# Two batches in one turn of the loop, in three of four blocks

### Which function is being tuned?

```python
x = L0_attn_x
xn = _layernorm(x, axis=-1)
x = x + _L0_attn_ref(xn, ...) + _L0_ffn_ref(xn, ...)   # decayed attention; rotary attention and experts
xn = _layernorm(x, axis=-1)
x = x + _L1_attn_ref(xn, ...) + _L1_ffn_ref(xn, ...)   # two Mamba layers (scan); attention
xn = _layernorm(x, axis=-1)
x = x + _L2_attn_ref(xn, ...) + _L2_ffn_ref(xn, ...)   # attention with ALiBi; routed experts
xn = _layernorm(x, axis=-1)
x = x + _L3_attn_ref(xn, ...) + _L3_ffn_ref(xn, ...)   # attention with relative positions; one expert per token
return x
```

### What was edited?

In the loops of the first, second and fourth block the count is halved, and the body is written twice in a turn: once for batch `pair * 2`, once for `pair * 2 + 1`. The third block's loop stays as it was. No instruction of a body is changed.

```diff
@@ run(e), for the four compute engines
-                with e.Fori(0, batches) as b:
-                    bodies[which](e, b, *plans[which], src, dst)
+                if which == 2:
+                    with e.Fori(0, batches) as b:
+                        bodies[which](e, b, *plans[which], src, dst)
+                else:
+                    with e.Fori(0, batches // 2) as pair:
+                        bodies[which](e, pair * 2, *plans[which], src, dst)
+                        bodies[which](e, pair * 2 + 1, *plans[which], src, dst)
@@ SyncE's own loop
-                with sp.Fori(0, batches) as b:
-                    bodies[which](sp, b, *plans[which], src, dst)
+                if which == 2:
+                    with sp.Fori(0, batches) as b:
+                        bodies[which](sp, b, *plans[which], src, dst)
+                else:
+                    with sp.Fori(0, batches // 2) as pair:
+                        bodies[which](sp, pair * 2, *plans[which], src, dst)
+                        bodies[which](sp, pair * 2 + 1, *plans[which], src, dst)
```

### What does the profiler show before the change?

The page is one execution under the profiler, slowest core; times in us unless marked ns, Lnnn a source line. Parts: engine busy times, 40 slices in busy tenths (PEclk is TensorE's granted clock), DMA queues, the critical chain, the costliest instruction groups (busy, mean ns, idle before and its releaser), DMA issues. The chain is left out here.

```text
span 8984.8 us, 101341 instructions
## 1 busy us (share of the span) xinstructions
PE 6939.4 (77%) x34496; PEld 3840.9 (43%) x34496; DVE 5395.3 (60%) x11704; ACT 3837.8 (43%) x9000; POOL 1489.0 (17%) x884
## 2 busy tenths in 40 slices
PE   7888888888876666666766667668888887877777
PEld 4444445444432323232333333235555554444444
DVE  5546446545558687877777777775544553544454
ACT  4435335344435454444545445443433341433343
POOL 0000000000004242424333333330000000000000
PEclk9999999999989898888888888889999998988889
DMA  1000000000000000000000000000000003434544
GB/s 55 3 6 3 5 4 4 6 3 3 6 30 0 6 0 6 0 6 3 3 3 3 3 3 3 3 21 30 6 8 8 5 6 105 124 102 114 138 131 112
DMA packets 174159, 242.28 MB, mean 27 GB/s; under 512 B 5504, under 2 KB 138752, under 8 KB 171776
## 3 DMA queue, kind: packets, MB, share of 16 engines
q1 hardware_dynamic: 173584, 234.82, 9.3%
HBM read 133.87 MB, written 101.45 MB: 26 GB/s over the span
## 5 line engine op out<-in xcount | busy, mean ns | idle before, releaser
L1301 POOL TENSOR_TENSOR arena<-arena 128x1024 f32<-128x1024 f32 x512 | 1205.2, 2355 | 1664.5 <-DVE arena L1367 1311.1
L802 ACT ACTIVATE arena<-arena 128x512 f32<-128x512 f32 (+3 forms) x2304 | 1390.2, 607 | 153.5 <-DVE arena L758 94.0
L1367 DVE TENSOR_TENSOR_SCAN arena<-psum,arena 128x512 f32<-128x512 f32 x1024 | 1190.0, 1203 | 0.0
L682 PE MATMUL psum<-const,arena 128*128 128x128 f32 x6912 | 1038.8, 290 | 103.9 <-ACT arena L789 76.0
L1246 PE MATMUL psum<-arena,const 128*128 128x512 f32 x2048 | 1020.7, 623 | 105.2 <-DVE arena L1342 66.6
L1287 ACT ACTIVATE psum<-arena 128x512 f32<-128x512 f32 x1024 | 707.0, 691 | 822.3 <-DVE arena L1367 822.1
L682 PEld LDWEIGHTS psum<-const,arena 128*128 128x128 f32 x6912 | 780.2, 146 | 574.1 <-ACT arena L802 319.7
L510 PE MATMUL psum<-arena 128*128 128x512 f32 (+5 forms) x1808 | 794.7, 590 | 76.9 <-DVE arena L531 29.2
L673 PE MATMUL psum<-arena 32*128 32x512 f32 (+6 forms) x4608 | 651.4, 566 | 178.9 <-DVE arena L761 107.0
L761 DVE CUSTOM_DVE_ANT_0 arena<-psum,edge 128x512 f32<-128x512 f32 (+3 forms) x1280 | 602.5, 527 | 240.8 <-PE psum L673 240.3
L789 ACT ACTIVATE arena<-psum 128x512 f32<-128x512 f32 (+3 forms) x1152 | 549.8, 481 | 281.3 <-PE psum L682 278.2
(11 more groups left out here) (178 smaller groups left out, 9133.7 us busy)
## 6 DMA issues: line engine op xcount, KB each, us to landing
rel_mid<-arena SPq DMA_DIRECT2D x32, 1026.0 KB, 11.6
arena<-rel_mid SPq DMA_DIRECT2D x32, 1024.0 KB, 5.6
rel_mid<-arena SPq DMA_DIRECT2D x32, 770.0 KB, 7.0
arena<-rel_mid SPq DMA_DIRECT2D x32, 768.0 KB, 4.3
rel_mid<-arena SPq DMA_DIRECT2D x32, 514.0 KB, 7.7
arena<-rel_mid SPq DMA_DIRECT2D x32, 512.0 KB, 4.1
x_sb<-x_mid SPq DMA_DIRECT2D x27, 512.0 KB, 3.8
x_mid<-acc_sb SPq DMA_DIRECT2D x24, 512.0 KB, 3.4
```

The costliest lines, as they stand in the source:

```text
L682: last = nc.tensor.transpose(ring_bank(s)[:, kb * P:(kb + 1) * P], at.t[:, (n - 1) % 2, e, kb * P:(kb + 1) * P], ident)
L802: nc.scalar.activation(strip, strip, ACT.Exp, scale=1.0 if at.mode == "decay" else -1.0, bias=at.nmx[:, 4 * (n % 2) + e:4 * (n % 2) + e + ...
L1301: nc.gpsimd.tensor_tensor(sc.hc[:, k % 4], sc.hs[:, k % 3], sc.c_all[:, k % 4].rearrange("p (o s) -> p o s", o=1).to_broadcast([P, NH, S]) ...
L1367: nc.vector.tensor_tensor_scan(sc.hs[:, m % 3, e], bank(2 + e), sc.dbx[:, m % 3, e], 0.0, ALU.mult, ALU.add).then_inc(scan_done, 1)
```

### How long did it take before?

| | |
|---|---|
| median of 3 runs | 8979.04 us (8976.61 to 8979.11) |
| profiled execution, its own time | 8986.56 us |
| its span | 8984.8 us, 101341 instructions |
| TensorE matmul busy | 6939.4 us (77%) |
| VectorE busy | 5395.3 us (60%) |
| ScalarE busy | 3837.8 us (43%) |
| GpSimd busy | 1489.0 us (17%) |
| mean granted TensorE clock | 0.898 |
| instruction queues q8 and q14 | 5.51 and 1.96 MB |

### Did it help?

New time over old: 0.9957, so close to no change.

| | before | after |
|---|---|---|
| median | 8979.11 us (8976.61 to 8991.36, 5 runs) | 8945.33 us (8936.17 to 8948.7, 5 runs) |
| ratio | | 0.9957 (95% interval 0.9943 to 0.9972) |
| span of the profiled execution | 8984.8 us | 8946.9 us |
| mean granted TensorE clock | 0.898 | 0.901 |

The kernel is 34 us faster. The first view is the tile view of x_sb in the changed kernel: what ended VectorE's idle time before the instructions that use x_sb, in us and times. It answers to the earlier trace rows.

What follows compares the result with a forecast made beforehand. The prediction put VectorE's delay in opening each batch after a jump on the path; removing 12 jumps would save 55 us, or 44 us at worst. It forecast 8926 us, range 8908 to 8945, with some 10 us either way for the clock.

Steps and rivals of the forecast that it cites:

- VectorE's idle time before an opening: Before the layernorm statistics on x_sb that open a batch: on the path, 104.8 us before 21 openings, 4.99 us each.
- 44 to 55 us: Gain at 12 removed jumps: each gap falls from 4.99 us to about 0.44 us, or 1.31 us at worst.
- the third block's seven turns: VectorE's gaps before these openings: 9.2 us, 1.31 us each, with the engines' meeting at batch end as releaser.
- the return to the top of a long body: In a first-block turn, after the engines' meeting: 4 us went on this, read as instructions being fetched anew.
- 10 us either way for the clock: After TensorE's earlier restart: whether its clock comes back at once was unknown, widening the range by some 10 us.
- The rival: Doubled body fetched anew inside: nothing saved at 12 joints, nine jumps cost 5 us more each; near 9024 us; slower 0.03.

### Why the prediction came close and was still too low

**What held.** A batch is opened by VectorE, with the statistics of the layernorm, and TensorE waits for what comes of it. The prediction said that VectorE's idle time before an opening lies on the path: 4.99 us on average after each jump back to the top of the first, second and fourth block's loop. In the doubled bodies 12 of 21 such jumps become joints, where the code runs straight on into the next batch. At all 12 the gap fell, to 0.92 us on average, which makes 12 x 4.07 = 49 us; the prediction had 44 to 55 us. This is the main cause of the outcome, 8945.3 us after 8979.1 us: 49 us were won at the joints, 24 us were lost in the third block, which the prediction did not foresee, and about 9 us more were won than these gaps explain.

**What the gap is.** It was read as instructions being fetched again after the jump. That was shown: at seven turns of the third block the gap came and went between 1.3 and 4.7 us when nothing but empty instructions was put ahead of the loop, and each stalled turn took about five more packets on the DMA queue q14, which carries instructions (239 packets became 276, 247 became 211). In every trace such a packet starts 1.8 to 2.7 us before each opening that stalled; around the third block's turns that did not stall there was none, but for one packet at one of 21 turns. The Trainium skill, page "Runtime: NRT & Kernel Launch", section "Instruction fetch mechanics", says that a taken branch to a target outside what the engine holds forces a fetch before execution goes on; the trace agrees, 4.7 us with the fetch against 1.3 us without it at the same jump. The same section of the Trainium skill says that instructions come in 16 KiB blocks; the instruction queue q8 moved 16.4 KB in a packet (5.51 MB / 336), but q14 moved 8.2 KB (1.96 MB / 239), and at six of the third block's seven turns in the changed kernel VectorE went on after one such packet, so for that queue the measurement differs and decides.

**The step that failed.** The prediction counted the third block's seven turns as 1.31 us before and after, since its loop was left alone. They became 4.73 us, a loss of 23.9 us that takes back half of the gain. No instruction of that loop was changed; it was moved. The longer bodies ahead of it in VectorE's list of instructions put its start at instruction 2485 instead of 1251, and at the new place the loop of 308 instructions is fetched again at every turn. With 46 empty instructions ahead of it in the changed kernel (start 2531, 1280 behind the old place) the turns were 1.3 us again and the kernel took 8919.7 us. With 210 in the kernel before (start 1461, 1024 ahead of the bad place) they were 4.7 us and that kernel took 9006.0 us against 8978.7 us. So without this loss the time would have been 8920 us, 6 us below the 8926 us predicted, and with it 8945.3 us, just above the upper end of the range of 8908 to 8945 us. The prediction also spoke of the return to the top of a long body. Length alone is not what counts: in the compiled program the fourth block's loop has 330 instructions, 22 more than the third's, and its turns took 4.7 us where the third's took 1.3 us.

**A gain that was left open.** The gaps alone would give 25 us and a time of about 8954 us, above the range. By the medians 8.7 us more were won; in the two profiled executions it was 12.8 us, 9.2 of them in the first block, whose batches last about 316 or 319 us. Over the first 126.7 us of a long one the granted clock was 0.92, of a short one 0.94. Over the whole launch it was 0.897 to 0.900 in 18 executions of the kernel before and 0.901 to 0.902 in the five of the changed kernel. The difference between 12.8 and 8.7 us is chance, by which executions were profiled: those of the kernel before spread from 8970.7 to 8991.4 us, and the profiled one, 8986.6 us, lay above their middle. The prediction had allowed 10 us either way for the clock, without saying which way. That this gain offset a third of the loss in the third block, and so brought the time to the edge of the range, was luck. Whether the change raises the clock, and by what, is open.

**VectorE is not the only one on the path.** The prediction named VectorE alone as the engine that delays the start. With the doubling for VectorE alone, and the third block's loop at a good place, the kernel took 8942.7 us against 8919.7 us with all engines doubled: at the eight joints of the first two blocks VectorE waited for ScalarE's square root, which came 4.9 us after the opening instead of 2.3, and 2.6 of the 4.1 us were lost. With VectorE and ScalarE doubled, and the third block's loop at the bad place, TensorE's first transposes came 0.5 us late at all 12 joints, and the kernel took 8961.4 us against 8945.3 us; the 0.5 us make 6 of these 16 us. The engines' returns hide behind each other; the full gain needs all three to run on. GpSimd and SyncE were not tried by themselves.

**The rival.** The prediction feared that the doubled bodies would be fetched anew inside, so that nothing is won at the joints, and that the jumps left would cost more. Neither came: the joints cost 0.92 us, and the nine jumps left 4.97 us each, after 4.99 before.

### What carries over to other kernels?

Where a loop on the chip has a long body, look at the idle time before the first instruction of a turn: here a jump whose target had to be fetched cost 4 us more than running on, and writing the body twice removed 12 of 21 such jumps. Every engine that the restart needs has to be freed of its jump: here VectorE, then ScalarE, then TensorE. And when code ahead of a loop grows, look at the turns of the loops that were not touched: a loop can start or stop being fetched again because it has moved. Here 46 empty instructions, put where the engine waits for weights anyway, showed it and mended it.

### What did the runs show of the hardware that was not expected?

- A VectorE loop of 308 instructions turned in 1.3 us at starts 1251 and 2531 of VectorE's list, and in 4.7 us at starts 1461 and 2485. The two good places are 1280 instructions apart, the two bad ones 1024. What happens at other places was not tried.
- A loop turn without a fetch is dearer than no jump by little: 1.30 us in the third block against 0.92 us at a joint in the others.
- A stalled turn of the third block took five packets of 8.2 KB on the instruction queue q14; in the kernel before, its turns took none until the loop was left.
- A jump back with a fetch took VectorE about 3.4 us longer than one without in the third block, and in the other blocks 4.1 us longer than a joint. ScalarE's was of like size: at the first joint with VectorE's loops alone doubled it began at 341.94 us, 3.2 us after GpSimd, which the meeting had let start at 338.75 us. TensorE, where it jumped and VectorE and ScalarE did not, began 4.33 to 4.49 us after VectorE's opening, and VectorE's layernorm covers all but 0.5 us of that.
